# A VectorE product of the selective scan moved from the end of a head pair into the next even head

## The chip, the core and the metric
The kernel runs on one core of one Trainium2 chip. The metric is the device time of one execution, in microseconds (us), as the median of several runs.

## The reference, cut to what matters
One decoder layer in three parts, each with a residual and a layer norm:

```python
x = _layernorm(x + attn(x, W_Q, W_K, W_V, W_O))        # 16 heads of 128, 4 x 256 tokens, causal
x = _layernorm(x + scan_block(ctx_1024, x, ...))        # state = state*dA + (d*u)*b ; y += state*c, 16 states
x = _layernorm(x + mixture(x, ...))                     # 16 experts, top 4, and a shared expert
```

The recurrence of the middle part runs over 256 time steps for 256 channels, 4 sequences and 16 states. The product of this case is `state * c`, which is then summed over the states into y. It does not depend on the attention part, so the kernel computes it beside the attention heads.

## The kernel before, in words
**Attention on TensorE.** `pair_pe` computes two heads (i = 0 is the even head, i = 1 the odd one), for eight pairs; pair 0 is written out, pairs 1 to 3 are a hardware loop, pairs 4 to 7 are written out again ("tail"). All matmuls are float32 split in a high and a low part: `split_mm` issues three (lines 1354 to 1356). TensorE fills units in a ring of four PSUM banks. In one head the units are, in order: 2 of q (for the next head), the second half of the output projection of the head before (not in the ring), 4 of transposed probabilities P (line 1406), 2 of k, 2 of z (the context), 4 of scores, then the first half of the output projection. A pair ends with 4 units of v for the next pair. A unit may start when the unit four before it has been read by VectorE (semaphore `bank_read`).

**Draining.** ScalarE copies a bank into a high part (`hi`, line 711), then VectorE subtracts that from the bank to get the low part (`lo`, line 1032, or 1034 for q). Both then count. Scores are masked and reduced on VectorE (lines 1074 and 1076), exponentiated on ScalarE (749, 751), their sums inverted on VectorE (1083), and normalised on ScalarE (758, 760); ScalarE's order puts the drains of the next q between the normalisations.

**The scan beside it.** There are 32 steps j (16 states times two halves of the tokens), two in each head. GpSimd makes `dbu` (line 479), ScalarE makes `da` (766), VectorE scans (1088, `scan(s, j)`) into one of two `state` buffers and multiplies by C (1096, `times_c(s, j, loads)`) into one of two `stage` buffers. GpSimd then issues a DMA that adds the product to y (487, `add_y`), which waits for semaphore `cmul`; SyncE loads the next B and C rows (`load_bc`, line 314) when the product four steps earlier is done. GpSimd also splits the weights of the coming heads into parts (446, 448; in the loop ScalarE makes the high part of wqk at 833 and GpSimd the low part at 634).

**GpSimd's order in an even head of the loop** (`whole_head`, a = 2p): `make_dbu`, the low part of wqk, `add_y` of step 2a - 2 (the product of this case), a wait for TensorE's first P unit, the split of wo, the split of wv, `make_dbu`, `add_y`.

**VectorE's order** is written out in `pair_dve`. In each head: q's low parts, the four low parts of P (`pT_lo`), in the odd head a product, k's low parts, a scan, z's low parts, the four masks, a product, the reciprocals, a scan. At the end of a pair come v's four low parts, with the third product of the pair (step 4p + 2) between the second and the third. In the head a = 14 the statistics of a layer norm (`stats(1, 0, turned)`, line 1210) stand behind `pT_lo`. In the expressions of the diff, j = 4p + 2i - 2 and s = 2 - 2i.

Of the kernel before, what the change touches and what calls it, by code (L numbers as in the profile page):

```python
# [106 lines left out]
def decoder_layer(nc, ins, out):  # L107
    with ExitStack() as ctx:
# [892 lines left out]
        def _(dve):  # L1001
# [27 lines left out]
            def lo(dst, hi_part, g, n_hi, scale=None, cols=CH):  # L1029
                dve.wait_ge(hi_done, n_hi)  # L1030
                if scale is None:
                    dve.tensor_tensor(dst, bank(g)[:, 0:cols], hi_part.bitcast(F32), ALU.subtract).then_inc(bank_read, 1)  # L1032
                else:
                    dve.scalar_tensor_tensor(out=dst, in0=bank(g)[:, 0:cols], scalar=scale, in1=hi_part.bitcast(F32),  # L1034
                                             op0=ALU.mult, op1=ALU.subtract).then_inc(bank_read, 1)

            def lo_qk(dst, src, g, n, c, scale=None):
                s = slice(c * CH, (c + 1) * CH)
                lo(dst[:, s], src[:, s], g, n + 1, scale)
# [14 lines left out]
            def softplus_quad(k):  # L1054

                for m in range(DM):
                    dve.wait_ge(squared[m], k + 1)
                    if k:
                        dve.wait_ge(quads[m], k)
                    dve.scalar_tensor_tensor(out=dt[:, m, :], in0=squares[k][:, m, :], scalar=LP * LP * LP_QUADS[k][1],  # L1060
                                             in1=dt[:, m, :] if k else soft_e[:, m, :], op0=ALU.add, op1=ALU.mult)\
                       .then_inc(quads[m], 1)

            def softplus_end():

                for m in range(DM):
                    dve.wait_ge(quads[m], len(LP_QUADS))
                    dve.scalar_tensor_tensor(out=dt[:, m, :], in0=soft_v[:, m].rearrange("p b s -> p (b s)"),
                                             scalar=0.0, in1=dt[:, m, :], op0=ALU.max, op1=ALU.add).then_inc(dt_done, 1)
# [21 lines left out]
            def times_c(s, j, loads, first=False):  # L1091
                dve.wait_ge(scanned, j + 3)
                dve.wait_ge(bc_load[s], loads)
                if not first:
                    dve.wait_ge(y_summed, 16 * (j - 1))
                dve.tensor_tensor(cstate[:, s % 2, :].rearrange("p (m t) -> p m t", t=CH),  # L1096
                                  state[:, s % 2, :].rearrange("p (m t) -> p m t", t=CH),
                                  c_all[:, s, :].unsqueeze(1).to_broadcast([P, DM, CH]), ALU.mult).then_inc(cmul, 1)
# [12 lines left out]
            def soft_size(m):  # L1111
                v = soft_v[:, m].rearrange("p b s -> p (b s)")
                dve.wait_ge(pre_read, 8 + 2 * m)
                dve.scalar_tensor_tensor(out=soft_e[:, m, :], in0=v, scalar=-1.0, in1=v, op0=ALU.mult,
                                         op1=ALU.max).then_inc(soft_abs, 1)
# [3 lines left out]
            def pair_dve(p, first, last, tail):  # L1119
                for i in range(2):  # L1120
                    base = PRE_UNITS + PAIR_UNITS * p + HALF_UNITS * i
                    hbase = PRE_HI + PAIR_HI * p + HALF_HI * i
                    gb = PRE_UNITS + HALF_UNITS * i
                    j = 4 * p + 2 * i - 2
                    a = 2 * p + i if tail else -1
                    s = 2 - 2 * i
                    loads = 32 * (p + i)
                    nxt = not (last and i == 1)
                    pt, z, hp, hz = (P_U, Z_U, 2, 8) if nxt else (P_U - 2, Z_U - 4, 0, 4)
                    if nxt:  # L1130
                        for c in range(NC):
                            lo_qk(q_lo, q_hi, gb + Q_U + c, hbase + c, c, QSCALE)
                    if first and i == 0:
                        soft_size(1)
                    for b in range(BATCH):
                        lo(pT_lo[:, b, :], pT_hi[:, b, :], gb + pt + b, hbase + hp + b + 1, cols=3 * P)
                    if first and i == 0:
                        dve.wait_ge(a_exp, 1)
                        dve.tensor_scalar(a_neg[:, :, :], a_neg[:, :, :], -1.0, None, ALU.mult).then_inc(a_done, 1)
                    elif first:  # L1140
                        softplus_quad(3)
                        softplus_end()

                        dve.wait_ge(dt_done, 2)
                        dve.memset(da[:, :, :, 0:1], 0.0).then_inc(scanned, 2)
                    elif i == 1:
                        if a == 15:
                            route_shares(0)
                        times_c(0, j, loads)
                    if a == 14:  # L1150
                        stats(1, 0, turned)
                    if nxt:
                        for c in range(NC):
                            lo_qk(k_lo, k_hi, gb + K_U + c, hbase + 6 + c, c)
                    if a == 13:
                        stats(0, 0, out_proj)
                    if not first and nxt:
                        scan(1, j + 1)
                    for c in range(NC):
                        lo_qk(z_lo, z_hi, gb + z + c, hbase + hz + c, c)  # L1160
                    if nxt:
                        for b in range(BATCH):
                            mask_scores(b, gb + S_U + b, base + S_U + b + 1)
                    if a == 15:
                        scan(1, j + 1)
                        route_top(0)
                        times_c(s + 1, j + 1, loads)
                    elif not first:
                        times_c(s + 1, j + 1, loads)
                        if i == 1:  # L1170
                            row_inverses(2 * p + i + 1)
                            scan(0, j + 2)
                            for t in range(2):
                                lo_v(t, PRE_UNITS + V_U + t, PRE_HI + PAIR_HI * p + 20 + t)
                            times_c(2, j + 2, 32 * (p + 1))
                        else:
                            row_inverses(2 * p + i + 1)
                            if a == 14:
                                lo_x2(0)
                            scan(0, j + 2)  # L1180
                    if first and i == 0:
                        softplus_quad(0)
                    if nxt and first:
                        row_inverses(2 * p + i + 1)
                    if first and i == 0:
                        softplus_quad(1)
                    if first and i == 1:
                        for m in range(DM):
                            lo_v(m, PRE_UNITS + V_U + m, PRE_HI + PAIR_HI * p + 20 + m)
                            scan(m, m)  # L1190
                            times_c(m, m, 32, True)
                if not last:
                    for t in range(2, 4):
                        lo_v(t, PRE_UNITS + V_U + t, PRE_HI + PAIR_HI * p + 20 + t)
                if tail and p == 6:
                    gating(0)
                if first:
                    scan(0, 2)
                    times_c(2, 2, 32)

            def stats(norm, half, ready):

# [33 lines left out]
            def route_shares(half):  # L1236
                ts = slice(4 * half, 4 * half + 4)
                r, v = 5 * half, 13 * half
                logits = acc_bank(half, 1)[:, 0:4 * NR].rearrange("p (t e) -> p t e", e=NR)
                dve.wait_ge(logit, half + 1)  # L1240
                dve.wait_ge(consts, 7)
                dve.tensor_reduce(lmax[:, ts], logits[:, :, 0:EXPERTS], AX.X, ALU.max).then_inc(route_v, 1)
                dve.tensor_scalar(gate[:, ts], logits[:, :, EXPERTS], -1.0, 80.0, ALU.mult, ALU.min).then_inc(route, 1)
                dve.wait_ge(route_v, v + 1)
                dve.tensor_tensor(lsub[:, ts, :], logits[:, :, 0:EXPERTS],
                                  lmax[:, ts].unsqueeze(2).to_broadcast([P, 4, EXPERTS]), ALU.subtract)\
                   .then_inc(route, 1)
# [465 lines left out]
```

## Time and profile before

| | before |
|---|---|
| median of 3 runs | 646.7 us (646.57 to 647.59) |
| the profiled execution's own time | 647.6 us |
| its span | 645.8 us |
| TensorE matmul busy | 583.4 us, 90% |
| VectorE busy | 439.1 us, 68% |
| GpSimd busy | 417.9 us, 65% |
| ScalarE busy | 376.7 us, 58% |

The span is what the profiler's records cover; 1.8 us of the execution's time lie around it. PE is TensorE, DVE is VectorE, ACT is ScalarE, POOL is GpSimd, SP is SyncE, L1096 is line 1096. In a row of a timeline the first number is the start in us from the span's start, the second is the duration in us, "x4" says that four like instructions follow each other in the row, and the brackets give the idle time of the engine just before it and what ended that. Attention and scan take the first 390 us or so, the mixture the rest.

### The profile page before, as it was taken

To read this page: it belongs to the slowest core of one execution; us is meant where nothing else is said; L and a number is where in the kernel's file an instruction comes from. 1 tells how busy PE (TensorE), PEld (TensorE's weight loads), DVE (VectorE), ACT (ScalarE), POOL (GpSimd) and SP (SyncE) were. 2 spreads that over 40 slices of the span, in tenths; PEclk is the share of its full clock that TensorE was granted. 3 is DMA by queue.
4 is the path that set the end of the run, shared out by engine and by line. 5 is a ranking of instruction groups with operands and counts; after the bars stand their busy time and mean duration, and the time that the engine had idled before them with its cause. 6 is when DMAs were issued, how large, how long until landed. Compare 5 with 4: busy or idle time off the path is not lost.

```text
span 645.8 us, 10917 instructions
## 1 busy us (share of the span) xinstructions
PE 583.4 (90%) x3588; PEld 510.4 (79%) x3588; DVE 439.1 (68%) x829; ACT 376.7 (58%) x878; POOL 417.9 (65%) x360
## 2 busy tenths in 40 slices
PE   7897786999999999999979856999999999999994
PEld 3757675898988978889879744888888888888884
DVE  3856877898989899898887977654435444433334
ACT  4789564878868776577886834356543323322222
POOL 5803976647667579775443886676787666666652
PEclk9989796999999999999989897899999999999998
DMA  6041037574656656556375557444553443333421
GB/s 233 1 147 58 1 77 177 107 171 100 144 129 150 164 118 161 142 140 157 73 174 112 125 128 186 129 119 138 157 167 105 111 109 108 105 105 110 116 64 65
DMA packets 40403, 78.84 MB, mean 122 GB/s; under 512 B 4548, under 2 KB 13132, under 8 KB 40236
## 3 DMA queue, kind: packets, MB, share of 16 engines
q1 hardware_dynamic: 35136, 60.64, 33.7%
q0 software_dynamic: 4608, 16.78, 13.2%
q10 hardware_dynamic: 620, 0.94, 0.7%
q8 instruction: 20, 0.33, 0.2%
q14 instruction: 19, 0.16, 0.1%
HBM read 59.47 MB, written 2.10 MB: 95 GB/s over the span
## 4 chain that ended last, share of the span: by engine, by line
PE 61%; DVE 14%; ACT 12%; issue 5%; DMA 3%; POOL 3%; SPq 0%; POOLq 0%; ACTq 0%; DVEq 0%
PE ring L1354 15%; PE ring L1355 14%; PE ring L1356 14%; PE acc L1354 5%; PE acc L1356 5%; PE acc L1355 5%; DVE state L1088 3%; ACT prob L751 2%; DMA y<-stage 2%; ACT prob L760 2%; ACT prob L749 2%; ACT prob L758 2%; PE ring L1406 1%; DVE z_lo L1032 1%; DVE q_lo L1034 1%
## 5 line engine op out<-in xcount | busy, mean ns | idle before, releaser
L1288 DVE TENSOR_TENSOR over_v_hi<-over_pT_hi,ring 128x512 f32<-128x512 f32 x56 | 38.5, 687 | 118.8 <-PE ring L1356 113.6
L479 POOL TENSOR_TENSOR dbu<-dtu,bc 128x1024 f32<-128x1024 f32 x32 | 79.2, 2477 | 35.5 <-DVE state L1088 35.4
L933 ACT ACTIVATE over_pT_hi<-ring 128x512 f32<-128x512 f32 x56 | 33.5, 599 | 97.4 <-PE ring L1356 95.5
L1354 PE MATMUL ring<-xT_hi,wqk_hi 128*128 128x512 f32 x208 | 85.3, 410 | 3.9 <-DVE pT_lo L1032 1.6
L1355 PE MATMUL ring<-xT_lo,wqk_hi 128*128 128x512 f32 x208 | 83.3, 400 | 0.0
L1356 PE MATMUL ring<-xT_hi,wqk_lo 128*128 128x512 f32 x208 | 82.9, 398 | 0.0
L1088 DVE TENSOR_TENSOR_SCAN state<-da,dbu 128x1024 f32<-128x1024 f32 x32 | 79.9, 2497 | 0.8 <-ACT da L766 0.8
L1296 DVE TENSOR_TENSOR over_v_hi<-over_v_hi,over_v_lo 128x512 f32<-128x512 f32 x56 | 58.8, 1054 | 10.3 <-POOL q_lo L645 4.0
L1354 PE MATMUL ring<-xT_hi,over_u 128*128 128x512 f32 x144 | 58.7, 408 | 5.3 <-DVE over_v_hi L1288 5.1
L645 POOL TENSOR_TENSOR q_lo<-over_v_hi,q_hi 128x512 fp32r<-128x512 f32 x28 | 37.0, 1338 | 34.7 <-ACT q_hi L940 32.1
L645 POOL TENSOR_TENSOR k_lo<-over_v_hi,k_hi 128x512 fp32r<-128x512 f32 x28 | 36.7, 1317 | 33.4 <-ACT k_hi L940 30.7
L1356 PE MATMUL ring<-xT_hi,over_u 128*128 128x512 f32 x144 | 58.0, 403 | 0.0
L1355 PE MATMUL ring<-xT_lo,over_u 128*128 128x512 f32 x144 | 58.0, 402 | 0.0
L487 POOL DMA_DIRECT2D y<-stage x32 | 28.4, 888 | 42.1 <-DVE stage L1096 22.9
L1096 DVE TENSOR_TENSOR stage<-state,bc 128x1024 f32<-128x1024 f32 x32 | 53.2, 1661 | 0.1
L1354 PEld LDWEIGHTS ring<-xT_hi,wqk_hi 128*128 128x128 f32 x208 | 40.3, 194 | 15.6 <-issue 3.1
L1354 PE MATMUL ring<-k_hi,q_hi 128*128 128x128 f32 (+1 forms) x128 | 39.6, 309 | 14.2 <-DVE z_lo L1032 8.4
L1356 PEld LDWEIGHTS ring<-xT_hi,wqk_lo 128*128 128x128 f32 x208 | 40.3, 194 | 9.0
L1355 PEld LDWEIGHTS ring<-xT_lo,wqk_hi 128*128 128x128 f32 x208 | 40.3, 194 | 7.1
L766 ACT ACTIVATE da<-dt,a_neg 128x510 f32<-128x510 f32 x64 | 42.3, 715 | 6.0 <-DVE state L1088 3.2
L1406 PE MATMUL ring<-ident,prob 128*128 128x128 f32 x192 | 29.1, 288 | 16.5 <-DVE q_lo L1034 13.5
L749 ACT ACTIVATE prob<-prob,smin 128x128 f32<-128x128 f32 x64 | 25.1, 392 | 29.9 <-DVE smin L1076 29.9
(206 smaller groups left out, 1996.0 us busy)
## 6 DMA issues: line engine op xcount, KB each, us to landing
bc<-bc_dram SPq DMA_DIRECT2D x64, 256.0 KB, 4.5
y<-stage POOLq DMA_DIRECT2D x32, 512.0 KB, 7.1
over_v_lo<-w_blocks SPq DMA_DIRECT2D x16, 512.0 KB
over_v_lo<-w_blocks SPq DMA_DIRECT2D x24, 256.0 KB
wqk_raw<-in_wqk SPq DMA_DIRECT2D x18, 256.0 KB, 4.0
wv_raw<-in_wf SPq DMA_DIRECT2D x14, 256.0 KB, 2.9
wqk_raw<-in_wf SPq DMA_DIRECT2D x14, 256.0 KB, 2.7
dt<-in_wf SPq DMA_DIRECT2D x12, 256.0 KB, 3.1
```

The source lines that it names most:

```text
L479: pool.tensor_tensor(dbu[:, s % 2, :].rearrange("p (m t) -> p m t", t=CH), dtu[:, :, half * CH:(half + 1) * CH], b_all[:, s, :].unsqueeze( ...
L645: pool.tensor_tensor(h_lo[i][:, s], hidw[:, s], h_hi[i][:, s].bitcast(F32), ALU.subtract)\
L749: act.activation(prob[:, b, 0:P], prob[:, b, 0:P], ACT.Exp, bias=smin[:, b, 0:1], scale=-1.0, accum_out=ssum[:, b, 0:1]).then_inc(exp_done, 1)
L766: part = act.activation(da[:, s, 2 * m:2 * m + 2, 1:], dt[:, m, half * CH:(half + 1) * CH].rearrange("p (b s) -> p b s", s=SEQ)[:, :, 1:], ...
L1088: dve.tensor_tensor_scan(state[:, s, :], da[:, s].rearrange("p b s -> p (b s)"), dbu[:, s, :], 0.0, ALU.mult, ALU.add).then_inc(scanned, 1)
L1096: dve.tensor_tensor(cstate[:, s % 2, :].rearrange("p (m t) -> p m t", t=CH), state[:, s % 2, :].rearrange("p (m t) -> p m t", t=CH), c_all ...
L1288: dve.tensor_tensor(hid[:, s], silu_g[:, s], bank(3 + 2 * c), ALU.mult).then_inc(hid_d, 1)
L1296: dve.tensor_tensor(hidw[:, s], hid[:, s], w_unit[i][:, s], ALU.mult).then_inc(hidw_d, 1)
L1354: pe.matmul(dst, lhs[0], rhs[0], start=start and n == 0, stop=False, skip_group_check=True)
L1355: pe.matmul(dst, lhs[0], rhs[1], start=False, stop=False, skip_group_check=True)
L1356: mm = pe.matmul(dst, lhs[1], rhs[0], start=False, stop=n == last, skip_group_check=True)
L1406: mm = pe.transpose(bank(g)[:, t * P:(t + 1) * P], prob[:, b, t * P:(t + 1) * P], ident[:, :])
```

## The change
The product of the pair's last scanned step (step 4p + 2) is taken out of the end of the pair (and, for pair 0, from the very end of its code, ahead of the next head's q) and put into the next even head, behind the four `pT_lo`, where the odd head already has a product. The number of products, of scans and of DMAs stays as it is. Each product still comes before the scan that overwrites its state.

```diff
-                    elif i == 1:
+                    else:
                         if a == 15:
                             route_shares(0)
-                        times_c(0, j, loads)
+                        times_c(s, j, loads)
                     if a == 14:
                         stats(1, 0, turned)
@@
                             scan(0, j + 2)
                             for t in range(2):
                                 lo_v(t, PRE_UNITS + V_U + t, PRE_HI + PAIR_HI * p + 20 + t)
-                            times_c(2, j + 2, 32 * (p + 1))
@@
                 if first:
                     scan(0, 2)
-                    times_c(2, 2, 32)
```

## Rows read from the trace of the kernel before

**Rows 1.** The page: TensorE's busy time, and the chain that ended last.
```profile
PE 583.4 (90%) x3588; PEld 510.4 (79%) x3588; DVE 439.1 (68%) x829; ACT 376.7 (58%) x878; POOL 417.9 (65%) x360
...
PE 61%; DVE 14%; ACT 12%; issue 5%; DMA 3%; POOL 3%; SPq 0%; POOLq 0%; ACTq 0%; DVEq 0%
```

**Rows 2.** TensorE's waits: for what; us in total, times, longest us.
```profile
PE ring L1406 <- DVE q_lo L1034: 13.5, 10, 4.1
```

**Rows 3.** Timeline of VectorE, end of pair 1 and even head of pair 2.
```profile
143.66 1.95 DVE L1032 TENSOR_TENSOR pT_lo<-ring,pT_hi 128x384 fp32r<-128x384 f32 x4 [0.79 <-ACT pT_hi L711]
147.03 0.69 DVE L1032 TENSOR_TENSOR k_lo<-ring,k_hi 128x512 fp32r<-128x512 f32 x1 [1.41 <-ACT k_hi L711]
...
148.57 2.31 DVE L1088 TENSOR_TENSOR_SCAN state<-da,dbu 128x1024 f32<-128x1024 f32 x1
```

**Rows 4.** Timeline of TensorE, the same pair: its two idle places.
```profile
144.28 0.50 PE L1354 MATMUL ring<-xT_hi,wqk_hi 128*128 128x512 f32 x1 [0.19 <-DVE pT_lo L1032]
...
160.91 0.54 PE L1406 MATMUL ring<-ident,prob 128*128 128x128 f32 x3 [0.89 <-DVE q_lo L1034]
```

**Rows 5.** Timeline of VectorE: products in the even head and in the odd head.
```profile
154.20 1.91 DVE L1096 TENSOR_TENSOR stage<-state,bc 128x1024 f32<-128x1024 f32 x1
...
162.55 1.22 DVE L1096 TENSOR_TENSOR stage<-state,bc 128x1024 f32<-128x1024 f32 x1
```

**Rows 6.** Timeline of GpSimd over the same two heads.
```profile
145.37 1.30 POOL L634 TENSOR_TENSOR wqk_lo<-wqk_raw,wqk_hi 128x512 fp32r<-128x512 f32 x1 [5.97 <-ACT wqk_hi L833]
...
152.62 2.40 POOL L479 TENSOR_TENSOR dbu<-dtu,bc 128x1024 f32<-128x1024 f32 x1
...
162.57 2.34 POOL L634 TENSOR_TENSOR wqk_lo<-wqk_raw,wqk_hi 128x512 fp32r<-128x512 f32 x1 [1.37 <-ACT wqk_hi L833]
```

**Rows 7.** Timeline, pair 1's odd head: a scan beside GpSimd's high part.
```profile
126.58 2.72 POOL L446 TENSOR_SCALAR wo_hi<-wo_raw 128x256 fp32r<-128x256 f32 x1
126.69 2.42 DVE L1088 TENSOR_TENSOR_SCAN state<-da,dbu 128x1024 f32<-128x1024 f32 x1
```

**Rows 8.** Timeline of VectorE, end of pair 0 and the scan after it.
```profile
99.94 1.23 DVE L1096 TENSOR_TENSOR stage<-state,bc 128x1024 f32<-128x1024 f32 x1
...
108.97 3.06 DVE L1088 TENSOR_TENSOR_SCAN state<-da,dbu 128x1024 f32<-128x1024 f32 x1
```

**Rows 9.** Timeline of GpSimd beside that scan.
```profile
108.59 1.29 POOL L448 TENSOR_TENSOR wv_lo<-wv_raw,wv_hi 128x512 fp32r<-128x512 f32 x1
```

**Rows 10.** Timeline of TensorE, even head of pair 1: its idle places.
```profile
101.90 1.54 PE L1406 MATMUL ring<-ident,prob 128*128 128x128 f32 x6 [4.08 <-DVE q_lo L1034]
...
112.67 0.33 PE L1354 MATMUL ring<-k_hi,q_hi 128*128 128x128 f32 x1 [0.84 <-DVE z_lo L1032]
```

**Rows 11.** Windows: us, busy PE, PEld, DVE, ACT, POOL (instructions), granted clock, DMA share, GB/s.
```profile
102.00:106.50 4.50, 4.50 (x14) 3.73 (x15) 2.41 (x5) 3.18 (x6) 3.33 (x4) 0.50 0.76 171
```

**Rows 12.** Timeline of VectorE in the tail: products, a scan, the statistics.
```profile
232.48 1.22 DVE L1096 TENSOR_TENSOR stage<-state,bc 128x1024 f32<-128x1024 f32 x1
...
257.54 3.35 DVE L1096 TENSOR_TENSOR stage<-state,bc 128x1024 f32<-128x1024 f32 x1
...
307.95 2.28 DVE L1088 TENSOR_TENSOR_SCAN state<-da,dbu 128x1024 f32<-128x1024 f32 x1
...
350.23 0.75 DVE L1210 BATCH_NORM_STATS2 stat<-acc 128x6 f32<-128x256 f32 x2
```

**Rows 13.** Timeline of GpSimd in the tail.
```profile
230.13 2.41 POOL L479 TENSOR_TENSOR dbu<-dtu,bc 128x1024 f32<-128x1024 f32 x1
...
257.41 2.39 POOL L479 TENSOR_TENSOR dbu<-dtu,bc 128x1024 f32<-128x1024 f32 x1
...
302.84 1.28 POOL L448 TENSOR_TENSOR wv_lo<-wv_raw,wv_hi 128x512 fp32r<-128x512 f32 x1
```

**Rows 14.** Timeline of TensorE, even head of pair 5: its idle place.
```profile
271.66 0.33 PE L1354 MATMUL ring<-k_hi,q_hi 128*128 128x128 f32 x1 [0.71 <-DVE z_lo L1032]
```

## The prediction, made before the changed kernel was run

> **What bounds the kernel now.** I read the page first. TensorE is busy for 90% of the span and holds 61% of the chain that ended last [rows 1]. A change on VectorE counts only where it alters TensorE's idle time, so I read TensorE's waits next: the largest is P's transposes waiting for q's low parts, 13.5 us in 10 waits, 4.1 us the longest [rows 2]. Then I went through the timelines of all engines at the seven places where the product leaves (ends of pairs 0 to 6) and the seven where it arrives (even heads of pairs 1 to 7), asking at each what TensorE waits for.
>
> **What a product costs.** Alone it takes 1.22 us, and a scan 2.28 us [rows 5, 12]. Some take longer. The product at 257.54 took 3.35 and ended at 260.89; GpSimd's two-input product had started 0.13 before it and ended at 259.80, so VectorE's ended 1.09 later, as if it had only then begun [rows 12, 13]. The same holds at 154.20: GpSimd's ends at 155.02, VectorE's at 156.11 [rows 5, 6]. The other way round, VectorE's product at 162.55 keeps its 1.22 and GpSimd's low part, begun 0.02 later, takes 2.34 instead of the 1.30 of 145.37 [rows 5, 6]. So of two such instructions the one that comes first runs and the other stands still. For a scan the rest behind GpSimd's end is 2.15: GpSimd's part ends at 109.88 and the scan at 112.03 [rows 8, 9]. Low parts read from PSUM (k_lo and the like) do not take part in this.
>
> The rows show one exception: a scan that began 0.11 after GpSimd's one-input high part ended after 2.42 us, 0.14 more than alone, and it was GpSimd that was stretched, to 2.72 [rows 7]. The Trainium skill ("SBUF — State Buffer", Who interferes with whom) says that whoever issues first holds the shared port pair for the whole instruction; the pairs of two-input instructions agree with that and rows 7 do not. Whether the first comer always wins decides between my forecast and rival A.
>
> **The parts, place by place.** Seven products go, seven come; SyncE's and GpSimd's DMAs are the same in number.
>
> *End of pair 0, -2.0 us.* The product at 99.94 stands straight ahead of q's low parts, for which TensorE idles 4.08 us at 101.90 [rows 8, 10]. Without it they start 1.2 earlier; q's high parts are long ready. Behind the P parts there is room for it ahead of k. It delays `add_y` on GpSimd and with it the split of wo and wv by 1 us or so. This takes wv's low part (108.59 to 109.88) out of the way of the scan at 108.97, which then takes 2.3 instead of 3.06 [rows 8, 9]; TensorE's 0.84 us wait for z's low part at 112.67 goes with it [rows 10]. 1.2 + 0.8 = 2.0; at least the 1.2 is to be had.
>
> *Ends of pairs 1 and 2 (loop), +1.2 us each.* At the leaving side nothing is won: the P parts wait 0.79 us for ScalarE already, which waits for TensorE, and TensorE idles only 0.19 us before k [rows 3, 4]. At the arriving side VectorE idles 1.41 us between the P parts (end 145.61) and k's low part (147.03) [rows 3], which looks like room for 1.22. But GpSimd starts the low part of wqk at 145.37, 0.16-0.24 us before VectorE gets there, and runs to 146.67 [rows 6]. The product then ends at 146.67 + 1.09 = 147.76, not at 146.8. k's low parts move 0.65 and 0.33 later, scan and z's low parts 0.4, and the scores by as much. Worse is what is queued behind it: GpSimd's `add_y` now waits for this product (147.8 instead of 146.6), and the splits of wo and wv and the next `dbu` stand behind it, so `dbu` runs from about 153.8 to 156.2 instead of 152.62 to 155.02 [rows 6]. The product behind the masks waits for that too: it ends at 156.2 + 1.09 = 157.3 instead of 156.11 [rows 5]. The reciprocals, the normalisations, q and P's last transposes, for which TensorE waits 0.89 us at 160.91 [rows 4], all hang on it in series: +1.2, which includes the 0.4. Bounds: 0 (if the product is not held up and slots in) and +1.6 (if the high part of wo is cut in two by the scan, as in rows 7).
>
> SyncE's `load_bc` behind the product goes from 140.6 to 147.8; its rows are needed only by the `dbu` that waits for the even head's last scan, and wqk's load behind it is not needed until the odd head. I cost both at nothing; if the load came 5 us later it would show as GpSimd waiting for a DMA.
>
> *End of pair 3, +1.5 us.* GpSimd is idle when the product arrives, so that itself is free. But `add_y` and all splits behind it move 2 us; `dbu` (230.13) would then start near 232.5, just ahead of the product at 232.48 + 0.1, which would be held till 234.9 + 1.09 = 236 instead of 233.7 [rows 12, 13]. About 0.8 of these 2.3 us are hidden by ScalarE's exponentials, which end later than the product. It is a close race: if VectorE is first the price is 0.1. I take 1.5.
>
> *End of pair 4, -1.1 us.* Here the product had been stretched to 3.35 [rows 12] and v's and q's low parts behind it do hold P's transposes, by about 0.5. Then the scan meets no weight part, and most of the 0.71 us wait at 271.66 goes [rows 14]. Bounds -0.5 and -1.2.
>
> *End of pair 5, +0.7 us.* Nothing won on leaving. wv's split, now at 302.84, is pushed behind the product to about 307.5 and holds the scan of 307.95 until 308.8 + 2.15 = 310.95 instead of 310.23 [rows 12, 13].
>
> *End of pair 6, +1.2 us.* The product comes ahead of the norm's statistics at 350.23 [rows 12], and there VectorE has no gap: statistics, GpSimd's power, k, scan, z and scores follow in series. 1.22 in full.
>
> **Sum:** -2.0 + 2 x 1.2 + 1.5 - 1.1 + 0.7 + 1.2 = +2.7 us. Against the profiled execution 647.6 + 2.7 = 650.3; it lies 0.9 above the median of the runs, so the forecast for the median is 646.7 + 2.7 = 649.4 us.
>
> **Rivals.**
> *A. The product fits in.* VectorE gets in ahead of or between GpSimd's parts, as in rows 7; for it speaks the 1.41 us gap and the odd head, where a product stands at this very place and costs 1.22. Then the loop's terms are 0 and pair 3's is 0.1: -2.0 + 0 + 0.1 - 1.1 + 0.7 + 1.2 = -1.1, 645.6 us. It decides at 145.5: who starts first.
> *B. The clock.* After the 4.08 us idle TensorE runs at a granted clock of 0.50, its 1.2 GHz level, from 102.0 to 106.5 [rows 11]. If the idle, now 2.9, no longer lowers it, these 4.5 us shrink by up to 2.25; I take 2: 649.4 - 2.0 = 647.4 us. Against it: an idle of 2.66 us stands just before. The Trainium skill ("TensorE: Matmul & The Clock Gate", Part 1) has the array drop to half its clock after idling and return after steady work; that the clock drops after idling, the trace agrees.
> *C. More is exposed.* The loop's terms are 1.6 each, and at pair 6 TensorE's longer waits lower its clock: 2 x 0.4 + 1.8 more, 652.0 us. It decides where the added wait falls beside one that exists.
> *D. It evens out.* All terms are a few tenths, since TensorE's queue absorbs them: 646.7 us.
>
> **How the numbers follow.** Forecast 0.50, A 0.24, B 0.12, C 0.08, D 0.06. A measurement can tell about 0.2%, 1.3 us: below 645.4 is faster, above 648.0 slower. Of the forecast 0.47 is slower and 0.03 within; with C's 0.08 slower is 0.55. A splits into 0.13 faster and 0.11 within, B into 0.04 and 0.08, D is within: faster 0.17, within 0.28. The range takes in A and most of C: 645.0 to 652.2.
>
> **What would show it.** In the loop's even heads: the product behind P takes 2.2 us, not 1.2, and the one behind the masks 2.6 instead of 1.91; TensorE's wait before P's last transposes stays and that before the scores grows by 0.4; a pair of the loop takes 1.2 us longer. At pair 0: the wait of 4.08 becomes 2.9, that of 0.84 goes. I am wrong if the product in the loop takes 1.22, or if `dbu` is behind VectorE's second product.

## The result, and the profile after

| | before | after |
|---|---|---|
| median of the runs beside each other | 646.6 us (646.25 to 647.59, 4 runs) | 654.4 us (653.2 to 656.48, 4 runs) |
| ratio, 95% interval | | 1.0121 (1.009 to 1.0152) |
| the profiled execution's own time / span | 647.6 / 645.8 us | 655.2 / 653.4 us |
| TensorE busy | 583.4 us | 588.2 us |
| TensorE's mean granted clock in that execution | 0.963 | 0.953 |

The kernel became 1.2% slower. The forecast was 649.4 us with a range up to 652.2; the direction was right, the time lies above the range.

The page of the changed kernel: its span, busy times and chain, beside [rows 1].
```profile
span 653.4 us, 10911 instructions
...
PE 588.2 (90%) x3588; PEld 514.1 (79%) x3588; DVE 432.4 (66%) x829; ACT 377.1 (58%) x878; POOL 422.4 (65%) x360
...
PE 63%; DVE 13%; ACT 9%; issue 5%; DMA 4%; POOL 4%; SPq 0%; POOLq 0%; DVEq 0%; ACTq 0%
```
The span grew by 7.6 us. TensorE issues the same 3588 matmuls, yet is busy 4.8 us longer; its idle time grew by only 2.8. Waits alone do not make the same matmuls busy for longer. That split is the case in short: the idle part is about the +2.7 of the forecast (0.8 of it stands ahead of 97 us, where nothing was changed), the busy part was not in the sum.

TensorE's waits in the changed kernel (for what; us in total, times, longest us), beside [rows 2].
```profile
PE ring L1404 <- DVE q_lo L1034: 13.9, 11, 2.9
...
PE ring L1352 <- DVE k_lo L1032: 4.9, 2, 4.1
...
PE ring L1404 <- ACT prob L758: 1.9, 2, 1.0
```
The wait of 4.1 us for q's low parts is gone (the longest is 2.9), but there is one more of that kind, and a new kind: two waits for ScalarE's normalised probabilities. Those for k's low parts were 4.2 us before; new in them is the 0.84 at 362.11 below.

VectorE's timeline, end of pair 1 and even head of pair 2, beside [rows 3, 5].
```profile
143.11 1.95 DVE L1032 TENSOR_TENSOR pT_lo<-ring,pT_hi 128x384 fp32r<-128x384 f32 x4 [0.96 <-ACT pT_hi L711]
144.98 2.22 DVE L1096 TENSOR_TENSOR stage<-state,bc 128x1024 f32<-128x1024 f32 x1
...
148.32 2.31 DVE L1088 TENSOR_TENSOR_SCAN state<-da,dbu 128x1024 f32<-128x1024 f32 x1
...
153.95 3.12 DVE L1096 TENSOR_TENSOR stage<-state,bc 128x1024 f32<-128x1024 f32 x1
```
GpSimd's timeline beside it, and one place in the tail, beside [rows 6, 13].
```profile
144.82 1.29 POOL L634 TENSOR_TENSOR wqk_lo<-wqk_raw,wqk_hi 128x512 fp32r<-128x512 f32 x1 [5.96 <-ACT wqk_hi L833]
...
147.82 0.87 POOL L487 DMA_DIRECT2D y<-stage  x1 [1.71 <-DVE stage L1096]
148.43 2.39 POOL L446 TENSOR_SCALAR wo_hi<-wo_raw 128x256 fp32r<-128x256 f32 x1
...
153.56 2.42 POOL L479 TENSOR_TENSOR dbu<-dtu,bc 128x1024 f32<-128x1024 f32 x1
...
237.72 2.40 POOL L479 TENSOR_TENSOR dbu<-dtu,bc 128x1024 f32<-128x1024 f32 x1
```
This is the chain of the forecast. GpSimd starts wqk's low part 0.16 us ahead of the moved product and ends at 146.11; the product ends at 147.20, 1.09 later. `add_y` waits for it (147.82), then wo's high part is cut by the scan and takes 2.39. So `dbu` starts 0.39 ahead of the product behind the masks, ends at 155.98, and that product ends at 157.07, again 1.09 later. The Trainium skill ("SBUF — State Buffer", Who interferes with whom) has the first to issue hold the shared port pair for its whole instruction; these two pairs agree.

TensorE's timeline at the places of the prediction, beside [rows 4, 10].
```profile
101.62 1.54 PE L1404 MATMUL ring<-ident,prob 128*128 128x128 f32 x6 [2.80 <-DVE q_lo L1034]
...
143.72 0.50 PE L1352 MATMUL ring<-xT_hi,wqk_hi 128*128 128x512 f32 x1 [0.19 <-DVE pT_lo L1032]
...
151.27 0.33 PE L1352 MATMUL ring<-k_hi,q_hi 128*128 128x128 f32 x1 [0.40 <-DVE z_lo L1032]
...
160.23 0.54 PE L1404 MATMUL ring<-ident,prob 128*128 128x128 f32 x3 [0.95 <-ACT prob L758]
...
161.87 0.79 PE L1404 MATMUL ring<-ident,prob 128*128 128x128 f32 x3 [1.10 <-DVE q_lo L1034]
162.31 0.78 PE L1352 MATMUL ring<-xT_hi,wqk_hi 128*128 128x512 f32 x1
...
185.48 0.50 PE L1352 MATMUL ring<-xT_hi,wqk_hi 128*128 128x512 f32 x1 [0.19 <-DVE pT_lo L1032]
...
242.91 1.15 PE L1404 MATMUL ring<-ident,prob 128*128 128x128 f32 x6 [1.69 <-DVE q_lo L1034]
...
362.11 0.33 PE L1352 MATMUL ring<-k_hi,q_hi 128*128 128x128 f32 x1 [0.84 <-DVE k_lo L1032]
...
365.49 0.33 PE L1352 MATMUL ring<-k_hi,q_hi 128*128 128x128 f32 x1 [1.74 <-DVE z_lo L1032]
```
The first k matmul at a pair's end (143.72, 185.48, then 225.89) is a good milestone. The pair between the first two takes 41.76 us, the next 40.41; before they took 38.76 and 38.93. Both have the same two waits (0.95 and 1.10, where one of 0.89 stood), which is +1.5. The first has 1.5 more, and the windows say of what.

Windows of the changed kernel (us, busy PE, PEld, DVE, ACT, POOL, granted clock, DMA share, GB/s): behind the waits in the loop's first pass and in its second, behind the wait at 242.91, and the 7 us behind the wait of 3.35 us in odd head 13.
```profile
162.00:166.50 4.50, 4.50 (x15) 3.64 (x16) 3.44 (x6) 2.97 (x6) 2.72 (x2) 0.62 0.57 126
202.00:206.50 4.50, 3.40 (x17) 2.66 (x18) 3.68 (x6) 4.20 (x10) 2.91 (x2) 1.00 0.89 189
244.00:249.00 5.00, 5.00 (x19) 4.11 (x19) 3.15 (x5) 2.71 (x5) 4.92 (x5) 0.66 0.32 49
336.11:343.11 7.00, 7.00 (x33) 7.00 (x34) 6.21 (x23) 5.82 (x21) 4.68 (x4) 0.51 0.59 201
```
The same stretches before, first and last.
```profile
161.20:165.70 4.50, 4.50 (x29) 3.91 (x28) 3.97 (x8) 4.06 (x8) 3.00 (x4) 1.00 0.57 130
...
331.11:338.11 7.00, 7.00 (x46) 7.00 (x47) 6.74 (x23) 6.29 (x23) 4.69 (x4) 0.76 0.60 195
```
A granted clock of 0.62 means that most of the stretch ran at 1.2 GHz instead of 2.4. It is not the same in each pass: after like waits the second pass kept 1.00. In odd head 13 the clock falls in both kernels; it stays down for about 3.4 us before (0.76 over 7 us) and for about 6.8 us after (0.51).

**Where the 7.6 us are**, by milestones: 1.0 before anything that was changed (P's first wait of [rows 10] comes at 97.28 instead of 96.28), -1.6 at pair 0, +3.0 and +1.5 at the ends of pairs 1 and 2, +0.4 over pairs 3 and 4's end (225.89 to 268.16), +0.6 from there to 325.12, +1.5 in odd head 13, +1.2 at pair 6's end, nothing behind. Of this, 1.5 in the loop and the 1.5 of head 13 are clock. So is something behind 242.91: to the wait before the last scores it takes 9.28 us (243.97 to 253.25), and 7.91 in e3, whose clock stayed up there, but by the pair's end only 0.6 of these 1.4 is left (24.19 against 23.60 us), since later waits are shorter. By places the clock costs 3.6 us, or 4.4 without that.

**A measure for the clock.** Each run lists its mean granted clock. As the clock has two levels, 1.0 and 0.5, the time at the lower one is 2 x (1 - clock) x span, and work done in it costs about half of it. "Rest" below is the time less that half. Idle time at the lower level costs nothing but is counted, so half of a difference is rather too much for the clock: in the two profiled executions it gives 6.8 us, where the places gave 3.6 to 4.4. Means over all runs of each kernel, with the runs of the kernel before on the same chip; the standard error of a mean lower-clock time is 0.6 to 1 us for before, 0.6 to 1.7 for the others (3.0 and 3.5 for e3 and e5).

| kernel | us | us at lower clock | rest | before on that chip: us, lower, rest |
|---|---|---|---|---|
| after, first runs | 654.6 | 58.8 | 625.2 | |
| after again (e12) | 654.1 | 57.0 | 625.6 | 647.5, 49.4, 622.8 |
| e1 pair 0 only | 646.5 | 51.0 | 620.9 | 647.8, 50.3, 622.7 |
| e2 loop only | 650.3 | 49.8 | 625.4 | the same |
| e3 tail only | 651.4 | 55.9 | 623.4 | the same |
| e4 sum behind the splits | 651.5 | 53.9 | 624.6 | the same |
| e5 filled, even heads | 666.2 | 59.4 | 636.5 | 647.5, 50.5, 622.2 |
| e6 behind all of v | 646.5 | 52.9 | 620.1 | the same |
| e7 sum first | 656.1 | 58.2 | 627.0 | the same |
| e9 pair 6 only | 649.1 | 51.5 | 623.3 | the same |
| e10 filled, odd heads | 650.8 | 51.6 | 625.0 | 647.5, 49.4, 622.8 |
| e11 before, filled | 648.1 | 51.6 | 622.3 | the same |
| e13 pairs 0, 4 and 5 | 646.4 | 53.5 | 619.7 | 647.2, 49.0, 622.7 |

### The profile page after: what moved, and what is told of

The parts are those of the page before. It is cut to its first block, busy times and chain, and to the rows that moved or that the text cites. A ratio compares the mean times of both kernels' runs of the same rounds, so it can differ in the third digit from the quotient of the medians.

```text
span 653.4 us, 10911 instructions
## 1 busy us (share of the span) xinstructions
PE 588.2 (90%) x3588; PEld 514.1 (79%) x3588; DVE 432.4 (66%) x829; ACT 377.1 (58%) x878; POOL 422.4 (65%) x360
## 4 chain that ended last, share of the span: by engine, by line
PE 63%; DVE 13%; ACT 9%; issue 5%; DMA 4%; POOL 4%; SPq 0%; POOLq 0%; DVEq 0%; ACTq 0%
PE ring L1352 15%; PE ring L1353 14%; PE ring L1354 14%; PE acc L1352 5%; PE acc L1354 5%; PE acc L1353 5%; DMA y<-stage 3%; DVE state L1088 3%; ACT prob L760 2%; DMA stage<-in_xT 1%; ACT prob L758 1%; PE ring L1404 1%; DVE z_lo L1032 1%; DVE dtu L1010 1%; DVE q_lo L1034 1%
## 5 line engine op out<-in xcount | busy, mean ns | idle before, releaser
L1088 DVE TENSOR_TENSOR_SCAN state<-da,dbu 128x1024 f32<-128x1024 f32 x32 | 78.1, 2440 | 0.8 <-ACT da L766 0.8
L1294 DVE TENSOR_TENSOR over_v_hi<-over_v_hi,over_v_lo 128x512 f32<-128x512 f32 x56 | 55.8, 1000 | 9.3 <-POOL q_lo L645 4.0
L1096 DVE TENSOR_TENSOR stage<-state,bc 128x1024 f32<-128x1024 f32 x32 | 51.8, 1618 | 0.1
```

Source lines behind the costliest of these rows:

```text
L1088: dve.tensor_tensor_scan(state[:, s, :], da[:, s].rearrange("p b s -> p (b s)"), dbu[:, s, :], 0.0, ALU.mult, ALU.add).then_inc(scanned, 1)
L1294: dve.tensor_tensor(hidw[:, s], hid[:, s], w_unit[i][:, s], ALU.mult).then_inc(hidw_d, 1)
```

## The experiments

The theories: **W**, the loss is the added waits (forecast; theory N in the expectations); **K**, a further part is TensorE's lower clock behind them (theory G there; the "Rival K" of e1 is another); and against both, that the held product itself is what costs, or something in the parts' interplay.

### One part of the change at a time: e1, e2, e3

All three give `pair_dve` two switches, so that a product can leave one pair's end and arrive in the next even head.
```diff
-def pair_dve(p, first, last, tail):
+def pair_dve(p, first, last, tail, arrive=False, leave=False):
...
-                    elif i == 1:
+                    elif i == 1 or arrive:
...
-                        times_c(0, j, loads)
+                        times_c(s, j, loads)
...
-                            times_c(2, j + 2, 32 * (p + 1))
+                            if not leave:
+                                times_c(2, j + 2, 32 * (p + 1))
...
-                    times_c(2, 2, 32)
+                    if not leave:
+                        times_c(2, 2, 32)
```
e1 moves the product of pair 0 alone, e2 those of pairs 1 and 2, e3 those of pairs 3 to 6.
```diff
 # e1
+            pair_dve(0, True, False, False, False, True)
+            pair_dve(1, False, False, False, True, False)
+            with dve.Fori(2, LOOPED) as p:
+                pair_dve(p, False, False, False)
 # e2
+            pair_dve(1, False, False, False, False, True)
+            pair_dve(2, False, False, False, True, True)
+            pair_dve(3, False, False, False, True, False)
 # e3
+            pair_dve(3, False, False, False, False, True)
+            for p in range(LOOPED, PAIRS):
+                pair_dve(p, False, p == PAIRS - 1, True, p - 1 in (3, 4, 5, 6), p in (3, 4, 5, 6))
```


> Only pair 0's product is moved into the next even head; the other six stay between v's low parts. VectorE's pair 1 is written out for it. Theory H (the places add up, and only the arriving products behind GpSimd's parts lose): TensorE's wait of 4.1 us ahead of P's third transposes becomes 2.8 and the wait for z's low part of 0.84 goes, as in the changed kernel: 1.5 us faster than before, 645.1 us. Rival K (the loss is spread over the kernel, a lower clock that comes with the order as such): no gain, 646.6 or more.

**Measured:** 646.92 beside 647.45 us, ratio 0.9982 (0.9956 to 1.0007). TensorE at the end of pair 0, in e1:
```profile
98.82 1.53 PE L1409 MATMUL ring<-ident,prob 128*128 128x128 f32 x6 [3.20 <-DVE q_lo L1034]
```
The wait shrank by 0.9 here (1.3 in the whole change), that for z is gone. The rest fell by 1.8 us, close to the 2.0, but only 0.5 to 1.3 us of it arrives in the time, and the interval does not tell the expected 1.5 from no gain at all.

> Only the products of pairs 1 and 2 are moved, into the even heads of pairs 2 and 3; VectorE's pairs 1 to 3 are written out. Theory H: in both even heads the product behind P takes 2.2 us, dbu moves to just ahead of the product behind the masks, which takes 3.1 us, and P's transposes wait twice, 0.95 and 1.1 us; 1.5 us each if TensorE's clock stays at its upper level, up to 3.0 where it falls behind these waits: 649.6 to 652.6 us. Rival F (the place in the head costs nothing, pair 0 and the tail lose all): 646.6 us.

**Measured:** 649.92 us, 1.0046 (1.0027 to 1.0065); the rest +2.7, the lower clock no longer than before. Milestones 142.02, 182.31, 222.72: pairs of 40.29 and 40.41 us, +1.5 each. TensorE in e2:
```profile
158.53 0.55 PE L1409 MATMUL ring<-ident,prob 128*128 128x128 f32 x3 [0.95 <-ACT prob L758]
...
160.18 0.54 PE L1409 MATMUL ring<-ident,prob 128*128 128x128 f32 x3 [1.10 <-DVE q_lo L1034]
```
The same two waits as in the whole change, and here no fall of the clock behind them (the second row takes 0.54, not 0.79). So +1.5 is the price of a moved product in the loop without the clock, and the waits bring the risk of the fall, not the fall each time.

> Only the products of pairs 3 to 6 are moved, into the even heads of pairs 4 to 7. VectorE's pair 3 is written out. Theory H: as the changed kernel lost 3.7 us from the even head of pair 4 to the end, 650.3 us; of it 1.2 at the statistics of head 14, the rest where GpSimd's parts come later and where the clock falls. Rival: only the 1.2 at head 14 is exposed, 647.8 us.

**Measured:** 651.77 us, 1.0063 (1.004 to 1.0086): the largest of the three, although its rest rose by only 0.7; the lower clock took 5.6 us more (standard error 3), 2.8 us in time. The three together give -0.18 + 0.46 + 0.63 = +0.91%, and the whole change +1.0 to +1.2%: the parts nearly add up.

What pair 3 costs is seen in VectorE's timeline of the whole change, beside [rows 12]:
```profile
235.95 1.21 DVE L1096 TENSOR_TENSOR stage<-state,bc 128x1024 f32<-128x1024 f32 x1
...
238.13 4.14 DVE L1088 TENSOR_TENSOR_SCAN state<-da,dbu 128x1024 f32<-128x1024 f32 x1
```
`dbu`, at 237.72, came behind the product (which kept 1.21) and held the scan instead: its end at 240.12 plus 2.15 is 242.27, where the scan ends. q's low parts come after it, and TensorE waits 1.69 at 242.91 for what was 0.93. Ahead of that something was won, since the earlier scan is no longer held. In e3:
```profile
228.91 0.33 PE L1357 MATMUL ring<-k_hi,q_hi 128*128 128x128 f32 x1 [0.23 <-DVE z_lo L1032]
...
238.56 1.15 PE L1409 MATMUL ring<-ident,prob 128*128 128x128 f32 x6 [1.69 <-DVE q_lo L1034]
239.63 0.50 PE L1357 MATMUL ring<-xT_hi,over_u 128*128 128x512 f32 x1
...
263.23 0.50 PE L1357 MATMUL ring<-xT_hi,wqk_hi 128*128 128x512 f32 x1 [0.19 <-DVE pT_lo L1032]
```
From the first k matmul at 221.53 to 239.63 it takes 18.10 us, before 17.56 (221.97 to 239.53): +0.5. From there to 263.23 it takes 23.60, before 24.27: -0.7 for leaving pair 4. After the same wait of 1.69 this execution kept its clock, that of the whole change did not (0.66).

### Pair 6 alone: e9

```diff
+            for p in range(LOOPED, PAIRS):
+                pair_dve(p, False, p == PAIRS - 1, True, p - 1 in (6,), p in (6,))
```


> Only pair 6's product is moved, ahead of the statistics of head 14. Theory H: these, k, the scan, z and the scores stand in series there, so 1.2 us more than before, 1.002; TensorE waits 0.84 us for k's low part, a wait that was not there. Rival: absorbed by a later wait, 1.000.

**Measured:** 649.45 us, 1.0021 (1.0 to 1.0042), +1.3 us. TensorE in e9:
```profile
355.37 0.33 PE L1356 MATMUL ring<-k_hi,q_hi 128*128 128x128 f32 x1 [0.84 <-DVE k_lo L1032]
...
358.75 0.33 PE L1356 MATMUL ring<-k_hi,q_hi 128*128 128x128 f32 x1 [1.74 <-DVE z_lo L1032]
```
From pair 6's first k matmul to the second row it takes 9.99 us (358.75 - 348.76), before 8.86: +1.13, the price of the whole product. The lower clock is 1.0 us longer, within its error. The clock loss that rival C set at this place did not show.

### What is held, and what is queued: e4 and e7

e4 keeps the moved products and issues GpSimd's sum of one behind the splits instead of ahead of them, in the loop's even heads.
```diff
-                if not first:
+                if not first and i == 1:
                     add_y(s, 0, 2 * a - 2)
                 past_turn(p, i)
                 split_wo(a + 1, 1 - i)
                 if i == 0:
                     split_wv(p + 1, 0)
+                if not first and i == 0:
+                    add_y(s, 0, 2 * a - 2)
```


> The changed kernel, but in the loop's even heads GpSimd issues the sum of the moved product behind its splits of wo and wv, so that these do not wait for the product. Theory Q (the wait for the product in GpSimd's queue makes dbu late, and that holds the product behind the masks): dbu returns to where it stood before, the product behind the masks takes 1.9 to 2.3 us, the second wait of P's transposes goes; 1 us per even head of pairs 2 and 3 and whatever the clock gives back: 650.5 to 652.4 us. The product behind P still takes 2.2. Rival P (the product behind P, held by wqk's low part, is what costs): 654 us, no difference from the changed kernel.

**Measured:** 651.3 us, 1.0058 (1.0035 to 1.008): half of the loss is gone. The product behind P is held as in the changed kernel, the one behind the masks less (VectorE, then GpSimd in e4):
```profile
146.03 2.22 DVE L1098 TENSOR_TENSOR stage<-state,bc 128x1024 f32<-128x1024 f32 x1
...
155.38 2.11 DVE L1098 TENSOR_TENSOR stage<-state,bc 128x1024 f32<-128x1024 f32 x1
...
153.69 2.71 POOL L479 TENSOR_TENSOR dbu<-dtu,bc 128x1024 f32<-128x1024 f32 x1
```
TensorE waits once ahead of P's last transposes, not twice:
```profile
162.31 0.54 PE L1406 MATMUL ring<-ident,prob 128*128 128x128 f32 x3 [1.10 <-DVE q_lo L1036]
```
A pair takes 39.80 us: +1.0 against before, not +1.5 or +3.0. So of the +1.5 of waits only 0.5 is gone, and with the second wait the fall of the clock. `dbu` did not return to its old place: its end at 156.40 is 11.62 us behind the pair's first k matmul (144.78), 10.74 before and 12.26 in the changed kernel. The product behind the masks is still held until 1.09 us after it.

e7 does the opposite: it issues the sum ahead of wqk's low part, so that this cannot start ahead of the product.
```diff
+                if not first and i == 0:
+                    add_y(s, 0, 2 * a - 2)
                 if first:
                     past_q(p, i)
                     split_wqk(a + 2, i)
                 else:
                     lo_part(wqk_raw[:, :], wqk_hi[i], wqk_lo[i], wqk_act, wqk_s, a - 1)
-                if not first:
+                if not first and i == 1:
                     add_y(s, 0, 2 * a - 2)
```


> The changed kernel, but GpSimd issues the sum of the moved product ahead of wqk's low part in the loop's even heads, so that it waits for VectorE before it starts that part. The product behind P then takes 1.22 instead of 2.2 us. Theory Q (GpSimd's queue, late by the wait for the product, is what costs): wqk's part, the splits and dbu are all still 1 us late, the product behind the masks still takes 2.5 to 3.1, and the time is the changed kernel's within 1 us: 1.010 to 1.013 of before. Rival P (the held product costs): both loop heads are cured, 3 us less than the changed kernel: 1.007.

**Measured:** 656.59 us, 1.0133 (1.0105 to 1.0162), no better than the change itself. VectorE in e7:
```profile
143.03 1.22 DVE L1098 TENSOR_TENSOR stage<-state,bc 128x1024 f32<-128x1024 f32 x1
...
146.07 3.21 DVE L1090 TENSOR_TENSOR_SCAN state<-da,dbu 128x1024 f32<-128x1024 f32 x1
...
152.60 3.10 DVE L1098 TENSOR_TENSOR stage<-state,bc 128x1024 f32<-128x1024 f32 x1
```
GpSimd in e7:
```profile
145.48 1.58 POOL L636 TENSOR_TENSOR wqk_lo<-wqk_raw,wqk_hi 128x512 fp32r<-128x512 f32 x1
...
152.20 2.41 POOL L479 TENSOR_TENSOR dbu<-dtu,bc 128x1024 f32<-128x1024 f32 x1
```
The moved product now runs in 1.22, and it helps nothing: wqk's part comes later and holds the scan instead (3.21), and `dbu` still starts 0.4 ahead of the second product. A pair takes 41.03 us (141.77 to 182.80), longer than e2's 40.29, although its product is not held; so rival P falls, with the reservation that the hold was moved to the scan and not removed. What the pair's length follows in all of these kernels is `dbu`'s end behind the first k matmul: 10.74, 11.62 (e4), 12.26 (the changed kernel and e2) and 12.84 us (e7), for pairs of 38.76, 39.80, 40.29 (e2) and 41.03. In the loop the cost of the waits is that GpSimd's work ends late.

### Is a part of it the clock? e5, e10, e11

The idea: put matmuls of zeros on an accumulator into the lengthened waits. They add work; if only waits count, the time cannot fall.
```diff
                         pe.wait_ge(probs_ready, 8 * a + 2 * b + 2)
                         turn_probs(gb + pt + b, b)
+                        if not first and i == 0 and b in (1, 2) and not (tail and a >= 12):   # e5
+                            for _ in range(7):
+                                pe.matmul(acc[:, 0:P], ident[:, :], mask[:, 0:P], start=False, stop=True,
+                                          skip_group_check=True)
```


> The changed kernel, with 7 transposes' worth of work (a product of the identity with zeros, added to the output's accumulator, so nothing changes in it) on TensorE behind P's second and behind its third unit of the even heads of pairs 1 to 5, where it idles 0.9 to 1.7 us. Added work: 70 matmuls of 0.12 us, 8.4 us, nearly all of it inside waits. Theory G (more than half of the loss is the lower clock that these idles bring): the time at the lower clock falls from about 59 us of an execution to 51 or less, and the kernel gains up to 4 us on the changed one: 650 to 652.5 us. Theory N (the loss is the waits alone): no gain, or up to 3 us lost where the filling runs past a wait: 654 to 657 us.

**Measured:** 665.46 beside 647.77 us, 1.0284 (1.0244 to 1.0323). The experiment missed its place. The waits that the change added in the loop lie in the odd heads' P (160.23 and 161.87 above), and the fill went into the even heads', where apart from pair 1's 2.80 there was no wait to fill. Among the costliest groups of e5 it stands as
```profile
L1502 PE MATMUL acc<-mask,ident 128*128 128x128 f32 x140 | 18.3, 286 | 0.0
```
with two records for each of the 70 matmuls. Seven matmuls took 1.73 us, where the expectation counted 0.12 us for one. The waits of 0.95 and 1.10 stayed, as did the lower clock (59.4 us), and some 11 us of pure work came on top. It says nothing on K.

e10 puts 3 and 4 of them into the odd heads' waits of the changed kernel; e11 puts 3 into the one wait of the kernel before.
```diff
+                        if not first and i == 1 and not (tail and a >= 12):
+                            for _ in range((0, 3, 4, 0)[b]):        # e11: (0, 0, 3, 0)
+                                pe.matmul(acc[:, 0:P], ident[:, :], mask[:, 0:P], start=False, stop=True,
+                                          skip_group_check=True)
```


> The changed kernel with its idle places of the odd heads filled: on TensorE 3 float32 matmuls (the identity with zeros, added to the output's accumulator, which they leave as it is; 0.25 us each) behind P's second unit and 4 behind its third, in the odd heads of pairs 1 to 5. In the heads of pairs 2 and 3 they lie within the waits of 0.95 and 1.1 us; in the others some 0.7 us each may be exposed. Theory G (these idles bring the lower clock): the time at the lower clock falls from about 59 us to 52 or less and the kernel gains 1 to 3 us on the changed one. Theory N (the clock has nothing to do with these idles): the lower clock's time stays, and the kernel is 0 to 3 us slower than the changed one.

**Measured:** 650.59 beside 648.1 us, 1.0048 (1.0024 to 1.0072). TensorE in e10:
```profile
158.75 0.83 PE L1502 MATMUL acc<-mask,ident 128*128 128x128 f32 x6
...
159.87 0.54 PE L1404 MATMUL ring<-ident,prob 128*128 128x128 f32 x3 [0.29 <-ACT prob L758]
160.25 1.06 PE L1502 MATMUL acc<-mask,ident 128*128 128x128 f32 x8
...
161.51 0.54 PE L1404 MATMUL ring<-ident,prob 128*128 128x128 f32 x3 [0.20 <-DVE q_lo L1034]
161.90 0.50 PE L1352 MATMUL ring<-xT_hi,wqk_hi 128*128 128x512 f32 x1
```
and the window behind it, in the columns of the windows above:
```profile
161.50:166.00 4.50, 4.49 (x26) 3.88 (x27) 3.94 (x7) 4.01 (x8) 2.93 (x3) 1.00 0.60 122
```
The waits end when they did, 0.29 and 0.20 us of them are idle, and the clock behind them is 1.00. A kernel that computes more is 3.3 us faster than the same kernel without the filling (650.8 against 654.1). The lower clock went from 57.0 to 51.6 us and the rest stayed (625.6 and 625.0). This shows K: half of 5.4 is 2.7 of the 3.3 us. In the profiled executions the gain over the unfilled kernel beside it (e12) lies at three places: 1.4 us in the loop's first pass, 1.8 in pair 4, where the wait of 1.68 became 1.01 and the clock stayed up, and 0.6 in odd head 13, where nothing was filled.

> The kernel before with 3 such matmuls (0.74 us together) behind P's third unit in the odd heads of pairs 1 to 5, inside the wait of 0.83 to 1.1 us there. Theory G: some of its 50 us at the lower clock go, 0 to 2 us faster, 0.997 to 1.000. Theory N: no difference, 1.000, or up to 1.003 where the filling is late.

**Measured:** 648.16 us, 1.001 (0.9986 to 1.0035). In the kernel before nothing was to be gained: its single wait of 0.89 was followed by a clock of 1.00 anyway. So what e10 repairs are the waits that the change added or lengthened; filling as such gains nothing.

> The changed kernel as it is, on the same chip as its filled form. Both theories: 1.010 to 1.015 of before. What it adds is the time at the lower clock of each execution beside before's: by the split into waits and clock, 59 us against 50, and a time less half of that which is 2.5 to 3 us above before's; by the rival, that the whole loss is added waits, the same time at the lower clock in both and 7 us more of the rest.

**Measured** (no edit, run beside e10 and e11): 654.04 us, 1.0099 (1.0061 to 1.0138). The lower clock took 57.0 us against 49.4, so of the +6.6 us in the means 3.8 is clock by this measure and 2.8 the rest; with the standard errors the 3.8 is good to about 0.9. TensorE's busy time agrees: 587.2 us in this execution, 3.8 more than before. The window of 162.0 to 166.5 shows a clock of 0.77 in this execution, 0.62 in the first.

### Placing the products better: e6 and e13

e6 moves pair 0's product as in e1, and puts the others behind all four of v's low parts, at the pair's end.
```diff
-                            times_c(2, j + 2, 32 * (p + 1))
...
                     for t in range(2, 4):
                         lo_v(t, PRE_UNITS + V_U + t, PRE_HI + PAIR_HI * p + 20 + t)
+                    if not first:
+                        times_c(2, 4 * p + 2, 32 * (p + 1))
```


> Pair 0's product in pair 1's even head (VectorE's pair 1 is written out), the other six behind all four of v's low parts and ahead of the next q, where VectorE idles 0.6 us before q's first and 0.7 before its second low part once the product is gone. Theory H: nothing is late there in the loop, pair 0's gain of 1.5 is kept, pair 4 gains 0.4: 2 us less than before, 0.997. Rival: the product ahead of q delays P's transposes by 0.5 us in each of six pairs: 1.5 us more than before, 1.002.

**Measured:** 646.81 us, 0.9984 (0.9957 to 1.001). The pairs of the loop take 38.90 and 38.94 us, as before; rest -2.1, lower clock +2.4 us.

e13 is e1 with the product behind all of v in pairs 4 and 5 alone.
```diff
-                            times_c(2, j + 2, 32 * (p + 1))
+                            if not leave and not (tail and p in (4, 5)):
+                                times_c(2, j + 2, 32 * (p + 1))
...
+                if tail and p in (4, 5):
+                    times_c(2, 4 * p + 2, 32 * (p + 1))
                 if tail and p == 6:
                     gating(0)
```


> The candidate: pair 0's product in pair 1's even head, those of pairs 4 and 5 behind all four of v's low parts (they had been stretched to 3.4 us between them), the other four where they were. By the places: 1.5 us less at pair 0, 0.7 less at pair 4, nothing elsewhere: 2.2 us less than before, 0.9966, if the time at the lower clock stays at 50 us. Rival: a lower clock for longer gives it back, 0.999 to 1.000.

**Measured:** 646.33 beside 647.11 us, 0.9985 (0.9964 to 1.0005). The rest fell by 3.0 us, the most of all kernels, and 2.2 of it was given back by 4.5 us more at the lower clock (standard error 1.2). No version is clearly faster than before. In the profiled execution of e13 the clock fell where it had not before behind two waits of pair 1's odd head (0.56 and 1.10 us, the second at 120.15, window clock 0.66 over the next 5 us), and in e13 and e6 it stayed down for 6.8 instead of 3.4 us in odd head 13. Whether that is the case in most executions is not shown.

## Why the prediction was right or wrong

**The direction and its mechanism were right.** The product takes 2.22 and the one behind the masks 3.12 (forecast 2.2 and 2.6), `dbu` starts ahead of the latter, and the wait before the scores in that head is 0.40. e4 and e7 show that the loop's waits follow the end of `dbu`, and so GpSimd's queue. The wait before P's last transposes did not stay, though: it became two, 0.95 and 1.10.

**The step that failed is the sum itself:** it priced each added wait at its own length and put the lower clock behind the waits at nothing. The forecast used a changed clock only in rivals, as a gain at pair 0 (B) and as a loss at pair 6 (C). The measured loss (e12) is +2.8 of rest, near the forecast's +2.7, and about 3.8 of clock, in the profiled execution in the loop, behind pair 3 and in odd head 13. The Trainium skill ("TensorE: Matmul & The Clock Gate", Part 1) has the array run at half its clock after idling; the traces agree for [rows 11] and show it here behind two waits of about 1 us each with three transposes between them. I had cited this for B's gain and had taken no loss from it into the sum. The parts:
- *Pair 0, -2.0:* -1.6. The wait of 4.08 became 2.80 and that of 0.84 went, but the work behind stayed at the lower clock (0.50 from 101.6 to 106.1), so B's gain did not come.
- *Loop, +1.2 each:* +1.5 each in waits (e2). wo's high part was cut by the scan, which I had as the upper bound (+1.6).
- *Pair 3, +1.5:* +0.5, and by another way. `dbu` missed the product and held the scan; the scan before it was released (z's wait 0.68 became 0.23). The forecast followed the first collision and not what the delay does to the next instructions.
- *Pair 4, -1.1:* -0.7 on leaving (e3), within the bounds. The rest is not shown: the wait of 0.71 went and the even head is 0.3 shorter (17.71 us for 17.98), but the odd head behind it is 0.8 longer (22.64 for 21.84). e9, where nothing was moved here, has 17.01 and 22.63, so these two heads also differ without the move.
- *Pair 5, +0.7:* nothing (308.51 to 325.12 is 16.61 us, before 303.62 to 320.13 is 16.51). wv's low part came behind the scan, which took 2.35.
- *Pair 6, +1.2:* +1.13, right.

The errors at pairs 3 and 5 (priced too high) and in the loop and at pairs 0 and 4 (too low) nearly cancel, so that the agreement of the +2.7 with the measured rest is partly luck. **Rival A** fell: in neither pass of the loop did the product get in first. **C** had a right cause, but set it at pair 6, where e9 shows none; its 652.0 was still the nearest.

## What to carry to other kernels

An instruction that seems to fit a gap must be asked who else is waiting for its result: here a 1.2 us product with room for it delayed a queue of splits on another engine, and these came back against the next product and scan. And where TensorE is 90% busy, an added wait can cost more than its length, here above all when it stood close to another one or had grown to 1.69 us; look at the granted clock behind each wait that a change makes longer, and put a price on it as a term of the forecast. Busy time that grows while the number of instructions stays the same is the sign.

## What the runs showed of the hardware that was not expected

- Two waits of 0.95 and 1.10 us, 1.6 us apart in start, were followed by 1.2 GHz in some passes (window clock 0.62, 0.77) and not in others (1.00) of the same kernel: at 4 of the 11 places where the profiles of the changed kernel, e12, e2, e5 and e7 have them. Filled to 0.29 and 0.20 us of idle (e10, with the other odd heads of pairs 1 to 5), the execution had 5.4 us less at the lower clock. A single wait at the same place, of 0.89 before and of 1.10 in both passes of e4, cost no clock. The single wait of 1.69 in pair 4 was followed by the lower clock in four profiles (the changed kernel, e12, e5, e7) and not in two (e3, e4).
- Odd head 13 took 17.86 us before and 19.39 after, with the same wait of 3.35 us ahead of it, and with no instruction of it changed: scores 2.31 or 2.92, V 5.91 or 6.60, about 3.4 or 6.8 us at the lower clock. A long form (18.83 to 19.40 us) is in the profiles of the changed kernel and of e3, e6, e7, e10, e12 and e13, the short one in e1, e2, e4, e5, e9 and e11. All kernels in which pair 5's product stayed in its place have the short form; of the nine in which it was moved seven have a long one. So the form may hang on that move; by what way is open.
- A scan behind GpSimd's two-input instruction ends 2.15 us after its end (242.27 after 240.12), a product 1.09 after it (147.20 after 146.11, 157.07 after 155.98): as the forecast had read it from the rows of before, now at three further places.
- Time won in waits was not all won: in e13 3.0 us less rest came with 4.5 us more at the lower clock.
